# The candidate list kept in one half of its scratch tile, and the turned tile's loads issued by ScalarE around its exponential

**Profile.** One profiled execution on the slowest core, in us unless ns is written; L12 is line 12 of the kernel. 1 busy time (PEld: TensorE's weight loads), 2 busy tenths in 40 slices (PEclk: granted clock), 3 DMA queues, 4 the chain that ended last, 5 costly groups with the idle time before them and its releaser, 6 DMA issues.

```text
span 2630.8 us, 37178 instructions
## 1 busy us (share of the span) xinstructions
PE 2305.1 (88%) x10052; PEld 1939.6 (74%) x10052; DVE 2178.9 (83%) x5558; ACT 1813.3 (69%) x1265; POOL 1194.5 (45%) x2952
## 2 busy tenths in 40 slices
PE   6879999999999999999976999989599999999834
PEld 3458887888888888887765878868487788878734
DVE  6498888888988888888715999988899999988983
ACT  3677777777787777777129777768478777877630
POOL 0134444444444444445003565545455555665452
PEclk9989999999999999999988999989799999999977
DMA  4247777777777777876792777757377767776644
GB/s 155 74 125 184 192 186 204 211 187 188 193 205 201 186 193 192 212 206 175 191 293 87 194 201 209 202 143 191 104 197 209 204 177 196 192 194 182 173 107 104
DMA packets 710707, 474.85 MB, mean 180 GB/s; under 512 B 556256, under 2 KB 627488, under 8 KB 693984
## 3 DMA queue, kind: packets, MB, share of 16 engines
q1 hardware_dynamic: 710368, 471.43, 66.8%
HBM read 305.63 MB, written 165.68 MB: 179 GB/s over the span
## 4 chain that ended last, share of the span: by engine, by line
issue 36%; POOLq 17%; DVE 16%; PE 13%; SPq 5%; POOL 5%; DMA 4%; DVEq 4%
POOLq L492 17%; PE psA L661 9%; DMA AT<-t_s 4%; DVEq L834 4%; SPq L374 3%; DVE M L924 3%; DVE cand L931 3%; DVE E L1136 2%; DVE E L1008 2%; POOL thr L526 2%; PE psR L642 2%; DVE M L1125 2%; SPq L385 1%; PE psL L618 1%; PE psL L619 1%
## 5 line engine op out<-in xcount | busy, mean ns | idle before, releaser
L661 PE MATMUL psA<-XA,AT 128*128 128x256 f32 x4096 | 953.4, 393 | 183.0 <-DMA AT<-t_s 183.0
L661 PEld LDWEIGHTS psA<-XA,AT 128*128 128x128 f32 x4096 | 827.5, 203 | 294.6 <-DMA AT<-t_s 199.9
L642 PE MATMUL psR<-XB,adj 128*128 128x257 f32 (+1 forms) x4096 | 912.4, 380 | 0.0
L642 PEld LDWEIGHTS psR<-XB,adj 128*128 128x128 f32 x4096 | 778.2, 190 | 116.0 <-DMA adj<-adj_dram 0.3
L761 ACT ACTIVATE sink<-E,thr 128x4096 uint8<-128x4096 f32 x192 | 712.2, 3709 | 215.8 <-DVE thr L909 109.7
L768 ACT ACTIVATE sink<-E,thr 128x4096 uint8<-128x4096 f32 x192 | 712.3, 3710 | 15.0 <-issue 0.4
L1136 DVE TENSOR_SCALAR_CACHE_REDUCE E<-psL 128x1024 f32<-128x1024 f32 x256 | 309.1, 1220 | 115.4 <-PE psL L619 104.5
L931 DVE MAX8 cand<-M 128x8 f32<-128x256 f32 x1040 | 352.2, 411 | 4.9 <-issue 0.2
L806 ACT ACTIVATE E<-E,negmax 128x4096 f32<-128x4096 f32 x64 | 237.0, 3704 | 159.6 <-DVE negmax L1189 159.6
L924 DVE SCALAR_TENSOR_TENSOR M<-E,thr 128x2048 f32<-128x2048 f32 x130 | 305.5, 2351 | 28.4 <-POOL thr L530 23.1
L618 PE MATMUL psL<-K,qt 128*128 128x512 f32 x512 | 229.8, 449 | 91.1 <-DVE E L1136 69.9
(11 more groups left out here) (175 smaller groups left out, 1977.5 us busy)
## 6 DMA issues: line engine op xcount, KB each, us to landing
adj<-adj_dram SPq DMA_DIRECT2D x512, 256.0 KB, 8.6
t_s<-M SPq DMA_DIRECT2D x512, 256.0 KB, 4.1
AT<-t_s SPq DMA_DIRECT2D x512, 256.0 KB, 6.2
qt<-q_s SPq DMA_DIRECT2D x64, 128.0 KB, 9.5
XB<-x_dram SPq DMA_DIRECT2D x4, 1024.0 KB, 9.8
zf<-x_s SPq DMA_DIRECT2D x32, 128.0 KB, 9.6
y_s<-y_t SPq DMA_DIRECT2D x32, 128.0 KB, 9.6
z_s<-z_t SPq DMA_DIRECT2D x32, 128.0 KB, 1.9
```

The costliest lines, as they stand in the source:

```text
L642: last = nc.tensor.matmul(psR[:, 0:w], adj[:, j % RING, k * P:(k + 1) * P], XB[:, jt, 0:w], start=False, stop=(jt == NT - 1))
L661: last = nc.tensor.matmul(psA[:, 0:D], lhs[:, h, j // 2, j % 2], XA[:, jt, 0:D], start=(jt == 0), stop=(jt == NT - 1))
```

**Timings so far.**

- median of 3: 2639.08 us (2627.49 to 2641.36)
- the profiled execution: 2632.61 us, span 2630.8 us
- TensorE busy: 2305.1 us (88%)
- VectorE busy: 2178.9 us (83%)
- ScalarE busy: 1813.3 us (69%)
- ScalarE's exponential (L806): 3704 ns each, idle before it 159.6 us for the maximum from VectorE (L1189)
- loads of AT from t_s: 512 issues on SyncE's queue, median 6.2 us to landing

**Reference program.**

```python
for n in range(STEPS):                      # 2
    q = Xa @ W1.T @ W2.T;  k = Xa @ W3.T
    probs = softmax(q @ k.T)                # 4096 x 4096
    keep = smallest prefix of the sorted row whose sum reaches 0.9
    A = probs * keep;  A = A / A.sum(-1)
    Xf = R @ Xf                             # R = (S + I) / its row sum
    Xa = A @ Xa
    Z = Z + Xf @ U1[n].T + Xa @ U2[n].T
out = x + layernorm(h + Z) * g + b          # h = relu(layernorm(x))
```

**Modification.**

`list_below` of either half writes M[:, 0:HALF], and `segments` of that half reads it there, with a fence between the first half's segments and the second half's list. VectorE's wait for the second half's store moves from before the second list to the end of the body. `load_turned` goes from SyncE to ScalarE: the four transfers of the first half are issued ahead of the exponential, those of the second half after it and the small exponential of `powers`.

```diff
 SyncE
-            def load_turned(G, h): ...
                     store_turned(G - 1, 0)
                     pieces(first_piece[n, b] + RING - places(n, b - 1)[3])
                     store_turned(G - 1, 1)
-                    load_turned(G - 1, 0)
-                    pieces(first_piece[n, b] + RING)
-                    load_turned(G - 1, 1)
                 pieces(first_piece[n, b] + RING)
 ScalarE
+            def load_turned(G, h):
+                act.wait_ge(m_stored[h], 64 * (G + 1))
+                if G > 0:
+                    act.wait_ge(attn_read, 2 * (G - 1) + h + 1)
+                for a in range(4):
+                    act.dma_start(AT[32 * a:32 * a + 32, h * HALF:(h + 1) * HALF],
+                                  t_s[G % 2, h, :, a].rearrange("c j b x -> c (j b x)")).then_inc(at_in[h][G % 2], 16)
                 if tile(b + 1):
                     sign_sum(n, b + 1, MID)
+                if tile(b - 1):
+                    load_turned(G - 1, 0)
                 if tile(b + 2):
                     act.wait_ge(rowmax_ready, G + 3)
                     nc.scalar.activation(E[(G + 2) % 3][:], E[(G + 2) % 3][:], ACT.Exp, ...)
                 if tile(b + 1):
                     powers(n, b + 1, MID)
+                if tile(b - 1):
+                    load_turned(G - 1, 1)
                 if tile(b + 2):
                     relu_sum(n, b + 2, FIRST)
 VectorE
-                V.scalar_tensor_tensor(M[:, c], e[:, c], thr[p], e[:, c], ALU.is_le, ALU.mult,
+                V.scalar_tensor_tensor(M[:, 0:HALF], e[:, c], thr[p], e[:, c], ALU.is_le, ALU.mult,
                                        accum_out=below2 if half else below)
-            def segments(s0, s1):
-                for s in range(s0, s1):
+            def segments(half):
+                for s in range(SEGS // 2):
                     w = N // SEGS
-                    V.max(cand[:, 8 * s:8 * s + 8], M[:, s * w:(s + 1) * w])
+                    k = half * SEGS // 2 + s
+                    V.max(cand[:, 8 * k:8 * k + 8], M[:, s * w:(s + 1) * w])
                 if tile(b):
-                    if G > 0:
-                        v.wait_ge(m_stored[1], 64 * G)
+                    fence()
                     list_below(G, 1)
                     fence()
                     above(G)
-                    segments(SEGS // 2, SEGS)
+                    segments(1)
...
                     keep(G, ekeep, 0)
                     keep(G, ekeep, 1)
+                    if G > 0:
+                        v.wait_ge(m_stored[1], 64 * G)
                     v.wait_ge(flag_ready, G + 1)
```

More of the change, by code:

```diff
@@ L376, in store_turned @@
                                  ).then_inc(m_stored[h], 16)
-            def load_turned(G, h):
-                sp.wait_ge(m_stored[h], 64 * (G + 1))
-                if G > 0:
[L383 to L386, removed]
             def body(n, b):
@@ L969, in window @@
                 list_below(G, 0)
+                fence()
+                segments(0)
+                fence()
                 list_below(G, 1)
@@ L972, in window @@
                 above(G)
-                segments(0, SEGS)
+                segments(1)
                 fence()
@@ L1204, in body @@
                     fence()
-                    segments(0, SEGS // 2)
+                    segments(0)
                 r = row(n, b)
```

**Predicted.** TensorE, waiting for AT, was taken as the bound in the first step, nearly gapless VectorE in the second. Gains of 30 + 12 less costs of 10 and 6 gave 26 us, that is 2613 us, between 2560 and 2670 us.

**Effect.** New time over old: 1.0254, so slower.

The changed kernel is slower: 2707.43 us, the median of 4 runs (2696.64 to 2711.43), against 2639.03 us before in the same comparison. The ratio is 1.0254, with a 95% interval of 1.0218 to 1.0290.

What follows compares the result with a forecast made beforehand.

Steps and rivals of the forecast that it cites:

- the gain of 30 + 12 us: TensorE's wait for AT, first step: about 30 of 43.6 us back; VectorE's wait for the attention product, second: 12 of 16.2.
- charged 10 us in all: ScalarE issuing the loads: up to 5.6 us a body, mostly absorbed by idling and waits; 10 us still reaches VectorE.
- the added fence: On VectorE, an estimated 0.1 us in each of 64 bodies, costing some 6 us.
- the moved wait gives nothing: VectorE's wait for the second half's store had long been met, so moving it gains nothing.
- The other side: Issues on ScalarE delay exponential, threshold, list and next turn about 1 us in 64 bodies: about 2680 us; slower got 0.24.

**Why the prediction was wrong.**

The prediction was 2613 us, faster by 26 us; measured were 2707 us, slower by 2.5%. The direction was wrong, and the main cause is one that the prediction had counted as a gain: the loads' move to a queue of their own. With the list alone changed the kernel took 0.65% more than before; with the loads moved as well, in an order in which ScalarE doesn't stand still, 2.34%; the whole change took 2.54%.

**The main cause.** SyncE's queue had put the transfers in the order in which they were needed: second store, loads, adjacency. On a queue of its own a load no longer waits its turn, but nothing waits for the load any more either. Times in the following count from the start of VectorE's first turn in a body (the block transpose of a kept half into M), as means over 28 bodies, for the first and the second step. The first half's load ran beside the second half's store, which landed at 18.7 and 19.9 us instead of 15.5 and 15.8 us, so the second half's load went out 3.2 and 4.1 us later. SyncE, rid of the loads, had by then issued the adjacency straight behind the store, ahead of that load. It landed at 30.5 and 31.3 us instead of 27.1 and 25.7 us, and TensorE, which had not waited for the second half in these bodies, now stood 1.9 and 2.9 us a body for it (worked out from the gaps ahead of its first matmul on that half).

Behind that wait TensorE was also slower. The 32 products of the second half took 7.9 and 8.3 us instead of 7.07 us, and in 11 and 18 of the 28 bodies the granted clock was below full speed during them, before in none; in one body it was 0.50 (1.2 GHz) for 2.8 us, right behind a wait of 3.01 us. The first half's products had this before, behind their own wait: they took 7.6 and 7.8 us and now take 7.1 and 7.2 us.

With all loads on ScalarE and arranged so that ScalarE doesn't stand still, the kernel took 2695.1 us, 46.5 us more than with the loads on SyncE and only the list changed. With half of the adjacency's bytes left out in both, the same two took 2621.8 and 2617.3 us, 4.5 us apart, and the second half landed at 26.8 and 26.6 us. So 42 of the 46.5 us went with half of those bytes: what the move costs is, on balance, that the loads share the transfer engines with the adjacency. On balance, because in the second step VectorE's wait for the attention product went from 1.26 us a body to none, while VectorE's own work took longer (see what stays open). The late store has its part in it: with the first half's load alone put back on SyncE, the store landed at 15.7 and 15.9 us and TensorE didn't wait for the second half, beside the whole adjacency; the kernel took 2667.0 us, as TensorE then waited longer for the first half.

The Trainium skill, page "DMA: Bandwidth & Descriptors", section "Issuing engines are not separate DMA queues", says that transfers started by different engines run on the same 16 DMA engines and interleave. The traces agree: in the changed kernel's second step the loads move 97 GB/s and the adjacency 173 GB/s in the same 2 us, 22 to 24 us after the turn, and the second half's load took 11.4 us from its first issue until all of it had landed, against 6.9 us in a kernel that holds the adjacency back until then. The page speaks of time that is only saved on the issuing engine; that a second queue can also cost time, here 42 us on balance, the runs add.

**The step that failed:** the gain of 30 + 12 us, which was to come from the first half's load because "it no longer stands behind the second store in one queue". The mechanism for the first half was right: its load went out 2.4 us earlier in the first step and 3.7 us in the second, not 0.9 us as the prediction had it, and landed 1.2 and 3.0 us earlier, and TensorE's wait for this half alone fell from 1.5 to 0.4 us and from 2.4 to 0.3 us a body. The second half took it back with its new wait, so that over the steady parts of the two steps the sum for both halves rose from 43.6 to 60.8 us and from 66.1 to 89.1 us. The prediction asked only what the first half would gain, and not what the store, the adjacency and the second half would lose.

**ScalarE's time.** The prediction let the second half's issues fall into 1.37 us in which ScalarE idles and charged 10 us in all. ScalarE instead waited for the late store: it stood 4.5 us in the first step and 6.0 us in the second between its exponential and the next sum (1.8 and 2.3 us before). Yet that was the smaller part: with that load issued behind the start of the sum the kernel took 2695.1 us, ratio 1.0234 against 1.0254 with overlapping intervals, and only the first step's bodies got shorter, by 0.52 us, which for 32 bodies is 17 us. There VectorE had waited for a copy of ScalarE's that stands behind the sums, 1.05 us a body in the changed kernel. So a charge of 10 us was about the right size, but by luck: it was charged for the issuing, and what the runs showed was a wait for a late store, which the prediction didn't have.

**The list.** Charged were 6 us for the added fence; with the list alone changed the kernel took 2648.6 against 2630.6 us, ratio 1.0065 (1.0043 to 1.0087). By the medians this term was too small by a factor of three. VectorE was 0.17 us later at the second list in each body, which is 11 us in 64 bodies, instead of the 0.1 us that were charged, a figure that was read from no row. That the moved wait gives nothing was right for the kernel before: the store had landed at 15.5 us and the list came at 18.8 us.

**The other side**, the way to a slower kernel that the prediction named, was put at 2680 us, through a delayed exponential. The exponential did start later, by 0.4 us in the first step and 1.2 us in the second, but the larger part of the loss ran through the transfers, on which the prediction had no rival at all.

**What stays open.** In the pair with half of the adjacency the second step was 0.97 us a body longer with the loads on ScalarE, though its second half landed in time and VectorE no longer waited for the attention product. VectorE's own work was 0.80 us a body longer, 0.76 us of it from the start of the scan of the sorted list to the end of the cut (2.91 us instead of 2.15 us), and GpSimd's adds of the layer norm fall into this stretch. The changed kernel has a part of this as well, 2.46 us there against 2.07 us before, which for 32 bodies is 12 us. This timeline of the kernel with the loads on ScalarE and half of the adjacency shows one such meeting:

```profile
1802.84 0.74 POOL L540 TENSOR_TENSOR y_t<-y_t,wkq 128x256 f32<-128x256 f32 x1
1802.91 0.68 DVE L953 TENSOR_TENSOR small<-order,target 128x1 f32<-128x1 f32 x1
...
1803.72 0.80 POOL L542 TENSOR_TENSOR y_t<-y_t,x_t 128x256 f32<-128x256 f32 x1
1803.85 0.73 DVE L958 SCALAR_TENSOR_TENSOR cand<-before,target,order 128x40 f32<-128x40 f32 x1
```

The first VectorE instruction takes 0.14 us where no such GpSimd instruction is beside it. In the second step it meets one in 29 of 32 bodies in this kernel and then takes 0.58 us, with the loads on SyncE in 23 of 32 and then 0.45 us. The Trainium skill, page "SBUF — State Buffer", section "Who interferes with whom", says that a VectorE instruction with two SBUF inputs contends with a GpSimd instruction that reads SBUF; the lines agree with it, but no run took this cost away by itself. Half of the adjacency's bytes were left out, not all, so how much of the 4.5 us is still sharing wasn't tried. Of the list's 18 us its one trace, an execution only 9 us longer than the one profiled before, holds 8 us in the bodies.

**What to carry to other kernels.**

A single queue is also a schedule: before a transfer moves to another engine's queue, write down what stood in front of it and behind it, and ask who will now run beside it and who will be issued earlier. In this kernel the transfer engines are busy for about 70% of the steady parts, and a transfer that started earlier took its rate from another. So follow the bytes to the last one that an engine waits for, here the second half and not the first. A wait on a compute engine's own sequencer is better put behind an instruction that is long enough to cover it; here that took ScalarE's standstill away, though little of the loss. And when a matmul engine is made to wait at a new place, look at the matmuls behind that place as well: here they became slower.

**What the runs showed that was not expected.**

ScalarE's sequencer issues transfers while its activation runs: in one body of the first step the first half's load was issued from 592.93 us on, inside a sum that began at 589.91 us and took 3.71 us, and only the issues that lasted past the end of the sum, to 595.38 us, held up the exponential (by 1.72 us). So the issue time, about 0.5 us a transfer, costs ScalarE nothing as long as an instruction ahead of it covers it and what the issue waits for has already come.

Holding the adjacency back until the second half had landed, in the kernel in which ScalarE doesn't stand still, cost as much as it gave (2696.2 and 2695.1 us): VectorE then stood 88.6 us in all ahead of the turn that begins a body, 53 times and up to 3.7 us, waiting for nothing that the profile names, while in the kernels that don't hold it this gap is 0.1 to 0.2 us a body. It went with the adjacency moving at the end of the body (181 GB/s from 6 to 4 us before the first step's turns, 8 GB/s with the list alone); its mechanism wasn't tried.
